# Attention scores and maxima in the row halves of TensorE, maximum rows placed by DMA

## What was changed

A side's 48 rows and its maximum rows now stand in a half of the partitions, side 0 from row 0, side 1 from row 64. Products of a side read the rows of that half alone, and the zeros are gone. A half has four maximum rows, two for each of two pairs of heads, with ones in the keys for the pair's own rows and zeros for the other's. In a slot, a score of one side and a maximum of the other with as many columns are issued in turn. Four transposes (eight before) yield eight maximum rows of 512, ScalarE copies them to a buffer, and two DMAs bring them to their rows; the first score of a group waits for these. Some semaphores in other layers are merged.

```diff
-TOP_AT = SIDES * KS
-STACK_ROWS = TOP_AT + SIDES * 2
+SIDE_AT = 64
+PAIRS = 2
+SCORE_ROWS = KS + 2 * PAIRS
...
-    q_stack = L.sb("q_stack", [STACK_ROWS, B, NH // 2, N], BF16)
-    k_stack = L.sb("k_stack", [STACK_ROWS, SIDES, B, NH // 2, N], BF16)
+    q_stack = L.sb("q_stack", [P, B, NH // 2, N], BF16)
+    k_stack = L.sb("k_stack", [P, B, NH // 2, N], BF16)
...
+    def score_rows(side):
+        return slice(SIDE_AT * side, SIDE_AT * side + SCORE_ROWS)
...
     def keep_top_rows(act, k):
+        act.wait_ge(row_mm, k + 1)
+        upto(act, row_in[k % 2], ROW_IN * (k // 2))
+        nc.scalar.copy(top_rows_turned[:, k % 2, :], shared_bf[0:TOP_ROWS, 0:N]).then_inc(row_ok, 1)
+
+    def place_top_rows(sp, k):
         b, g = divmod(k, GROUPS)
-        act.wait_ge(row_mm, k + 1)
-        nc.scalar.copy(q_stack[TOP_AT:STACK_ROWS, b, group_pairs(g), :], shared_bf[TOP_AT:STACK_ROWS, :].rearrange(
-            "r (j n) -> r j n", n=N)).then_inc(row_ok, 1)
+        sp.wait_ge(row_ok, k + 1)
+        for side in range(SIDES):
+            of_side = top_rows_turned[side * 2 * PAIRS:(side + 1) * 2 * PAIRS, k % 2, :]
+            sp.dma_start(q_stack[top_rows_of(side), b, group_pairs(g), :],
+                          of_side.unsqueeze(1).broadcast_to([2 * PAIRS, PAIRS, N])).then_inc(row_in[k % 2], 16)
...
-    def score(pe, k, i):
+    def score(pe, k, i, m):
...
+        tile, at = (((0, 0),), ((3, 0), (1, P)), ((2, 0), (2, 2 * P)))[kt][m]
+        pair = (g * GH + heads[i::2][m if kt == 2 else 0]) // 2
+        product = nc.tensor.matmul(ps[:, score_bank(k) + i, at:at + N - tile * P],
+                                   k_stack[score_rows(i), b, pair, tile * P:tile * P + P],
+                                   q_stack[score_rows(i), b, pair, tile * P:N], start=True, stop=True)
...
+    def top_product(pe, t, i, m):
         b, n = divmod(t, TOP_SLOTS)
+        qt, head, c = top_unit_parts(n, i)[0][::-1][m]
+        product = nc.tensor.matmul(top_bank(t, i)[:, c:c + (qt + 1) * P],
+                                   q_stack[side_rows(i), b, head // 2, qt * P:qt * P + P],
+                                   k_stack[side_rows(i), b, head // 2, 0:(qt + 1) * P], start=m == 0,
+                                   stop=masks_on_vector(t), skip_group_check=True)
...
     def top_rows(pe, k):
         pe.wait_ge(parts_ok, 2 * (k + 1))
-        for pair in range(GH // 2):
-            for t in range(T):
-                at = pair * N + t * P
-                last = nc.tensor.transpose(shared_bf[TOP_AT:STACK_ROWS, at:at + P], top_parts[:, k % 2, t, :, :, pair],
-                                           core.ident_bf[:, :], tile_position=(0, TOP_AT))
+        for t in range(T):
+            last = nc.tensor.transpose(shared_bf[0:TOP_ROWS, t * P:t * P + P],
+                                       top_parts[:, k % 2, t, :, :, :].rearrange("p s j u -> p (s j u)"),
+                                       core.ident_bf[:, :])
...
-        for i in range(2):
-            if live(t - SCORE_LAG):
-                score(pe, t - SCORE_LAG, i)
-            if live(t):
-                top_products(pe, t, 1 - i)
+        if live(t - SCORE_LAG):
+            for i in range(2):
+                for m in range(products(t)):
+                    score(pe, t - SCORE_LAG, i, m)
+                    if live(t):
+                        top_product(pe, t, 1 - i, m)
+        elif live(t):
+            for m in range(products(t)):
+                for i in (1, 0):
+                    top_product(pe, t, i, m)
...
+            for w, part in LAY_OUT[1]:
+                att.lay_out(sp, 1, w, part)
+                if (w, part) == (0, 1):
+                    att.place_top_rows(sp, 0)
+            for half in range(2):
+                for w in range(2):
+                    att.load_stacks(sp, 1, half, w)
+                att.place_top_rows(sp, 1 + half)
+            for k in range(3, att.PLACED):
+                att.place_top_rows(sp, k)
```

More of the change, by code:

```diff
@@ L742, in causal_attention @@
     top = L.sb("top", [P, T, GROUPS, SIDES, GH // 2])
-    top_parts = L.sb("top_parts", [P, 2, T, SIDES, 2, GH // 2], BF16)
+    top_parts = L.sb("top_parts", [P, 2, T, SIDES, PAIRS, 2], BF16)
+    TOP_ROWS = SIDES * PAIRS * 2
+    top_rows_turned = L.sb("top_rows_turned", [TOP_ROWS, 2, N], BF16)
     group, rsums = a.rearrange("p t d -> p (t d)"), L.sb("rsums", [P, T, GH])
@@ L750, in causal_attention @@
     row_stats, row_mean = L.sb("row_stats", [P, 6]), L.sb("row_mean", [P, 2])
-    row_step_ok, w_o_ok = L.sem("row_step_ok"), L.sem("w_o_ok")
+    w_o_ok = L.sem("w_o_ok")
     ones_ok, future_ok, ones_in = L.sem("ones_ok"), L.sem("future_ok"), L.sem("ones_in")
@@ L763, in causal_attention @@
     row_mm, row_ok = L.sem("row_mm"), L.sem("row_ok")
+    row_in = [L.sem("row_even_in"), L.sem("row_odd_in")]
     score_mm, exp_ok, causal_ok = L.sem("score_mm"), L.sem("exp_ok"), L.sem("causal_ok")
@@ L776, in causal_attention @@
     shared_bf = shared.bitcast(BF16)
-    FIXED_IN = 16 * 3 * SIDES
+    FIXED_IN = 16 * SIDES * PAIRS * 2
+    ROW_IN = 16 * SIDES
     STACK_IN, LAID_IN = 16 * 2 * 2, 16 * PARTS
     def side_rows(side):
-        return slice(KS * side, KS * (side + 1))
+        return slice(SIDE_AT * side, SIDE_AT * side + KS)
+    def score_rows(side):
+        return slice(SIDE_AT * side, SIDE_AT * side + SCORE_ROWS)
     def group_pairs(g):
@@ L786, in top_rows_of, with pair_rows @@
     def top_rows_of(side):
-        return slice(TOP_AT + 2 * side, TOP_AT + 2 * (side + 1))
+        return slice(SIDE_AT * side + KS, SIDE_AT * side + SCORE_ROWS)
+    def pair_rows(side, pair):
+        first = SIDE_AT * side + KS + 2 * pair
+        return slice(first, first + 2)
     def pairs(half):
@@ L799, in load_fixed @@
         for side in range(SIDES):
[L800 to L804, removed]
+            for pair in range(PAIRS):
+                for at, fill in ((pair, ones), (1 - pair, zeros[0:2, 0:N])):
+                    for_pairs = k_stack[pair_rows(side, pair), :, at::PAIRS, :].rearrange("r u h n -> r (u h) n")
+                    sp.dma_start(for_pairs, fill.unsqueeze(1).broadcast_to([2, B * NH // 2 // PAIRS, N])
+                                 ).then_inc(ones_in, 16)
     def lay_out(sp, b, w, part):
@@ L823, in load_stacks @@
         for side in range(SIDES):
-            stack = (q_stack, k_stack[:, side])[w]
+            stack = (q_stack, k_stack)[w]
             sp.dma_start(stack[side_rows(side), b, pairs(half), :], source[2 * half + side]).then_inc(
@@ L915, in split_top @@
         src = top[:, :, g, :, :]
-        first, second = (top_parts[:, k % 2, :, :, part, :] for part in range(2))
+        first, second = (top_parts[:, k % 2, :, :, :, part] for part in range(2))
         nc.vector.tensor_scalar(first, src, -1.0, None, ALU.mult).then_inc(parts_ok, 1)
@@ L937, in centre_out @@
     def centre_out(dve):
[L940 to L943, removed]
+        nc.vector.bn_stats(row_stats[:, :], w_o[:, :]).then_inc(w_o_ok, 1)
+        dve.wait_ge(w_o_ok, 1)
+        nc.vector.bn_aggr(row_mean[:, :], row_stats[:, :]).then_inc(w_o_ok, 1)
+        dve.wait_ge(w_o_ok, 2)
         nc.vector.tensor_scalar(w_o[:, :], w_o[:, :], row_mean[:, 0:1], None, ALU.subtract).then_inc(w_o_ok, 1)
@@ L1059, in score_bank @@
         return BK_MORE if k >= FIRST_MORE and (k - FIRST_MORE) % 2 == 0 else BK_SCORE
-    def score(pe, k, i):
+    def score(pe, k, i, m):
         b, n = divmod(k, TOP_SLOTS)
         g, j = divmod(n, UNITS)
[L1065 to L1070, removed]
-        kt, heads = UNIT[j]
[L1072 to L1078, removed]
+        if m == 0:
+            if j == 0 and i == 0:
+                group = k // UNITS
+                pe.wait_ge(row_in[group % 2], ROW_IN * (group // 2 + 1))
+            if k == FIRST_MORE:
+                tops_read(pe)
+            else:
+                upto(pe, exp_ok, 2 * k + i - (3 if k > FIRST_MORE else 1))
+        kt, heads = UNIT[j]
+        tile, at = (((0, 0),), ((3, 0), (1, P)), ((2, 0), (2, 2 * P)))[kt][m]
[3 more added lines that the diff above has]
+                                   q_stack[score_rows(i), b, pair, tile * P:N], start=True, stop=True)
+        if m == products(k) - 1:
+            product.then_inc(score_mm, 1)
@@ L1080, in top_bank, with products @@
     def top_bank(t, i):
         return ps[:, BK_TOP + t % 2 * 2 + i, :]
-    def top_products(pe, t, i):
+    def products(t):
+        return 1 if t % UNITS < 2 else 2
+    def top_product(pe, t, i, m):
         b, n = divmod(t, TOP_SLOTS)
[L1086 to L1092, removed]
+        qt, head, c = top_unit_parts(n, i)[0][::-1][m]
[3 more added lines that the diff above has]
+                                   stop=masks_on_vector(t), skip_group_check=True)
+        if i == 0 and m == products(t) - 1 and masks_on_vector(t):
+            product.then_inc(top_mm, 1)
@@ L1149, in out @@
     def out(pe, b):
-        pe.wait_ge(w_o_ok, 1)
+        pe.wait_ge(w_o_ok, 3)
```

(37 more changed lines are left out.)

## The program it belongs to

```python
q, k, v = split_heads(x @ Wq.T), split_heads(x @ Wk.T), split_heads(x @ Wv.T)   # 16 heads, 8 features, 512 positions
q, k = _apply_rope(q), _apply_rope(k)
scores = jnp.einsum('bhtd,bhsd->bhts', q, k) * scale
scores = jnp.where(causal[None, None], -jnp.inf, scores)
attn = jax.nn.softmax(scores, axis=-1)
out = jnp.einsum('bhts,bhsd->bhtd', attn, v)
return merge_heads(out) @ Wo.T
```

## Baseline

| | us |
|---|---|
| time, median of 3 runs | 231.83 (230.95 to 233.78) |
| time of the profiled execution | 232.56 |
| span of its slowest core, core 1 | 230.6 |
| TensorE busy | 202.9 (88%) |
| VectorE busy | 164.7 (71%) |
| ScalarE busy | 109.1 (47%) |
| GpSimd busy | 66.9 (29%) |
| scores, line 1075, 128 matmuls | 29.4 |
| maxima, line 1087, 128 matmuls | 28.9 |

### Its profile

How to read it: one execution, slowest core, us unless ns; L and a number is a source line. 1 busy time by engine, 2 the same in 40 slices (tenths; PEclk the granted TensorE clock), 3 DMA queues, 4 the chain that set the end, 5 groups by cost and what they waited for, 6 DMA issues and landing times.

```text
span 230.6 us, 3752 instructions; the slowest of 8 cores (223.6 to 230.6 us)
## 1 busy us (share of the span) xinstructions
PE 202.9 (88%) x1240; PEld 114.7 (50%) x1240; DVE 164.7 (71%) x605; ACT 109.1 (47%) x182; POOL 66.9 (29%) x85
## 2 busy tenths in 40 slices
PE   6698999989889888689999999988798969999991
PEld 2244664754365345344454444733324645479691
DVE  3388488779989678999879888696456971863424
ACT  2134414600163013696886887769722655355400
POOL 5351011113101117433323323245510930071202
PEclk9799999999999999999999999999979997999999
DMA  6787970000045623254000000000000000000101
GB/s 123 183 181 212 178 122 9 0 0 1 0 157 119 191 82 136 97 177 143 3 0 3 1 0 3 0 0 3 3 0 0 3 0 0 0 0 3 46 3 47
DMA packets 12219, 12.83 MB, mean 56 GB/s; under 512 B 1352, under 2 KB 9736, under 8 KB 12200
## 3 DMA queue, kind: packets, MB, share of 16 engines
q1 hardware_dynamic: 11912, 12.52, 21.4%
q10 hardware_dynamic: 288, 0.07, 0.2%
HBM read 7.22 MB, written 3.67 MB: 47 GB/s over the span
## 4 chain that ended last, share of the span: by engine, by line
PE 37%; DVE 9%; ACT 7%; issue 4%; POOLq 0%; POOL 0%; DVEq 0%; ACTq 0%
PE ps L1120 7%; PE ps L1075 6%; PE ps L1608 4%; ACT e_space L1000 4%; PE ps L1087 4%; PE ps L1618 3%; PE ps L1630 2%; PE ps L1590 2%; PE ps L1132 1%; PE ps L1572 1%; DVE moe_top L1395 1%; PE ps L1140 1%; DVE x L950 1%; DVE att_masked L898 1%; ACT att_q_stack L1011 1%
## 5 line engine op out<-in xcount | busy, mean ns | idle before, releaser
L1000 ACT ACTIVATE e_space<-ps 128x512 f32<-128x512 f32 x80 | 43.5, 601 | 9.0 <-PE ps L1075 7.3
L898 DVE CUSTOM_DVE_ANT_0 att_masked<-ps,future 128x384 bf16<-128x384 f32 (+2 forms) x96 | 41.9, 487 | 7.5 <-PE ps L1087 6.2
L975 POOL TENSOR_SCALAR_AFFINE_SELECT e_space<-e_space 128x512 f32<-128x512 f32 (+1 forms) x40 | 21.8, 545 | 46.0 <-ACT e_space L1000 46.0
L1075 PE MATMUL ps<-att_q_stack,att_k_stack 100*128 100x512 bf16 (+3 forms) x128 | 29.4, 304 | 4.6 <-ACT e_space L1000 3.3
L1087 PE MATMUL ps<-att_k_stack,att_q_stack 96*128 96x512 bf16 (+3 forms) x128 | 28.9, 299 | 3.0 <-DMA att_k_stack<-att_laid_out 1.2
L1120 PE MATMUL ps<-e_space,att_v 128*32 128x512 f32 (+3 forms) x256 | 23.1, 456 | 0.0
L1075 PEld LDWEIGHTS ps<-att_q_stack,att_k_stack 100*128 100x128 bf16 x128 | 9.9, 98 | 22.6 <-issue 9.2
L135 PE MATMUL ps<-cos 128*128 128x512 f32 x38 | 16.7, 594 | 0.9 <-DVE late_space L387 0.9
L1496 POOL TENSOR_TENSOR layer_space<-layer_space 128x512 f32<-128x512 f32 x8 | 10.1, 1278 | 22.2 <-DVE layer_space L1423 22.1
L1087 PEld LDWEIGHTS ps<-att_k_stack,att_q_stack 96*128 96x128 bf16 x128 | 11.8, 97 | 8.6 <-issue 2.3
L1395 DVE TENSOR_REDUCE moe_top<-ps 128x1 f32<-128x512 f32 x16 | 10.4, 686 | 5.1 <-PE ps L1559 4.9
(11 more groups left out here) (204 smaller groups left out, 391.1 us busy)
## 6 DMA issues: line engine op xcount, KB each, us to landing
att_k_stack<-prep_space SPq DMA_DIRECT2D x2, 768.0 KB
att_laid_out<-prep_space SPq DMA_DIRECT2D x4, 384.0 KB, 3.2
att_q_stack<-att_laid_out SPq DMA_DIRECT2D x8, 192.0 KB
att_k_stack<-att_laid_out SPq DMA_DIRECT2D x8, 192.0 KB
att_laid_out<-prep_space SPq DMA_DIRECT2D x4, 256.0 KB, 3.4
x<-in_x SPq DMA_DIRECT2D x2, 256.0 KB, 6.6
w<-in_w SPq DMA_DIRECT2D x2, 256.0 KB, 5.7
att_laid_out<-prep_space SPq DMA_DIRECT2D x4, 128.0 KB, 3.0
```

Source lines behind the costliest of these rows:

```text
L898: r = nc.vector.tensor_tensor_reduce(masked[:, i, at:at + w], banks[:, i, at:at + w], future[:, N - w:N], 1.0, LOWEST, ALU.add, ALU.max, t ...
L975: nc.gpsimd.affine_select(blocks, blocks, pattern, ALU.is_ge, 0.0, 0, -1).then_inc(causal_ok, 1)
L1000: nc.scalar.activation(e[:, j, i * N:i * N + N], ps[:, score_bank(k) + i, :], ACT.Exp, scale=DH ** -0.5).then_inc(exp_ok, 1)
L1075: last = nc.tensor.matmul(ps[:, score_bank(k) + i, at:at + N - tile * P], k_stack[:, i, b, pair, tile * P:tile * P + P], q_stack[:, b, pai ...
```

## Measured

Run time went down by 1.3%.

The changed kernel took 229.84 us (median of 9 runs, 228.47 to 230.48). Its time is 0.9874 of the kernel before's, with a 95% interval of 0.9844 to 0.9904: 1.3% faster. The ratio is taken from undisturbed executions of both kernels, so it isn't the ratio of the medians. In a later set of runs the ratio was 0.9904 (0.9866 to 0.9941).

A forecast was written before the change was run, and what follows sets the result against it. TensorE was taken to set the pace, with VectorE close behind and taking over after the change. 231.8 - 4 - 1 - 0.5 + 0.5 = 226.8 us, 8 times in 10 between 223.0 and 231.5.

The forecast's parts named there:

- TensorE sets the pace with 52.8 us of products in single file: From 84 to 156 us, score and maximum products were said to keep TensorE busy 27.7 + 25.1 us, one after another.
- VectorE is close behind: Between 114 and 126 us, VectorE works 5.16 and 5.36 of 6 us, against TensorE's 5.56 and 5.82.
- overlap frees TensorE of up to half of them: From 84 to 156 us, paired products in opposite row halves save up to half of 52.8 us, less where tiles are narrow.
- VectorE takes over: VectorE then sets the pace; its idle time, 1.48 us of 12, would be 5.4 us from 100 to 144 us.
- 4 us of gain from 100 to 144 us: Of VectorE's 5.4 us idle in this stretch, 4 us was expected as gain, since three engines still wait for each other.
- The copy halves and gives 0.5 us: The copy of the maximum rows, 1004 ns, eight times, should about halve and give 0.5 us on the path.
- 1 us behind 144 us: Behind 144 us, where maxima run out and scores stand alone, a further gain of 1 us.
- Nothing in the ten slots of maxima alone: In the first ten slots, VectorE already sets the pace, so no gain was expected.
- 0.5 us lost by rows that come late in the first two groups: The first two groups' row DMAs share their queue with batch 1's stacks, costing 0.5 us.
- nothing in later ones: In later groups, four slots of about 1.8 us lie between rows and their use, so DMA transfers cost nothing.

## Review

### Why the prediction was right in direction and wrong in size

The main cause of the measured outcome: **the change holds two savings that don't add where the groups are steady. The shorter way of a group's maxima to their rows (four transposes for eight, a copy of 0.58 us for 1.00) alone takes a group from 8.95 to 8.30 us, the row halves with the old copy take it to between 8.22 and 8.27 us, and both together take it to about 8.28. And the row halves bring TensorE's clock down to half for 14 to 17 us, which gives part of the gain back.** A group's time is here the gap from one split of row maxima on VectorE to the next; eight groups make seven gaps. In the kernel before with the short copy alone, the time was 0.9843 of the kernel before's (0.9777 to 0.9909), the seven gaps came to 59.5 us on all cores for 62.33, and no clock fell to half there. With row halves and the long copy the ratio was 0.9978 (0.9938 to 1.0018), no gain that can be measured, and the gaps came to 60.2 to 62.7 us. With both, as changed, it was 0.9874 (0.9844 to 0.9904) and the gaps 59.5 to 62.0 us. The ratios are from different sets of runs, and that the short copy alone is faster than both together is not shown, as their intervals overlap.

- *TensorE sets the pace with 52.8 us of products in single file, and VectorE is close behind; overlap frees TensorE of up to half of them, VectorE takes over; 4 us of gain from 100 to 144 us.* VectorE did take over: after, it was busy 5.61 of 6 us where TensorE was busy 4.45. The size failed. Gaps 3 to 6, which fill this stretch, came to 34.8 to 35.5 us for 35.6: a gain of 0.2 to 0.8 us in place of 4. The three steady gaps gained 0.67 us each, and the third group at half clock gave 1.3 to 1.7 us of it back. The 52.8 us were misread too, as they add records that overlap: both kinds of product together kept TensorE busy 38.1 us before and 28.2 after. And the overlap was not needed for the steady gain: with the short copy and whole rows a group took 8.30 us. There TensorE was busy 5.82 to 6.00 of 6 us and VectorE 5.45 to 5.61, so this way ends with TensorE full, at less than 0.1 us from the pace that VectorE sets after the change. By these busy times the two limits lie close together, which is why the savings don't add.
- *The copy halves and gives 0.5 us.* The copy went from 1004 to 575 ns as forecast. Its worth was mis-sized: with the transposes it took the seven gaps from 62.33 to 59.5 us, 2.8 us, when it was the only change. The chain of waits of the kernel before had it in a group's end: transposes, copy, exponential, next score.
- *No term for the clock.* The sum, 226.8 us or 5 us less than before, had none; the measured 0.9874 is some 2.9 us of 230. The granted clock was full in the kernel before in this stretch on seven cores of eight, and I took it as given. After the change it was at the lower of its two levels, 1.2 GHz, on all cores from between 93 and 99 us to between 110 and 113 us. Before it fell, TensorE had slots of maxima alone, with products side by side that used to stand in file. The second group, wholly at half clock, still took 8.10 us, as VectorE set the pace there. The third took 10.04 to 10.45 us; with spare products that held the clock it took 8.22 us, and on two cores whose clock came back early 8.58. So the low clock cost 1.5 to 2.2 us there, and where it fell again near 141 us another 1.5 us (the last gap 11.9 for 10.36). That thinner work loses the clock with whole rows too was shown by the kernel before with half of the columns of the maxima in slots 0 to 9: the clock fell on all cores and the kernel got slower, 233.75 and 234.1 us for 229.97. All these falls are to 0.50. The Trainium skill, "TensorE: Matmul & The Clock Gate", section "What's actually happening", says that "the default state is throttled, and activity releases the throttle"; the falls behind thinner work agree with it, but TensorE's busy time does not tell them apart, as said below.
- *1 us behind 144 us.* It was more where the clock held: the last gap fell from 11.87 to 10.36 us, and from the last split to the end such cores took 72.5 to 72.7 us for 73.5. Here the two savings do add: the last gap was 11.47 us with the short copy alone and 10.85 with row halves and the long copy. Where the clock fell a second time before the last split, the last gap gained nothing.
- *Nothing in the ten slots of maxima alone; 0.5 us lost by rows that come late in the first two groups, nothing in later ones.* The first gap was 6.2 to 6.9 us in the profiled execution and 6.8 to 7.1 in the next, for 6.74, and the second 8.10 as before: nearly nothing, as forecast. The rows of the first two groups did not come late. The only wait for rows, 0.8 us on every core, came behind 154 us, at the last group, where the forecast had none.

Had the clock held, the seven gaps between groups would sum to 57.7 to 58.7 us, 3.7 to 4.6 less than the 62.33 before: 6.21 to 6.77 + 8.10 + 8.22 to 8.58 + 3 x 8.28 + 10.36, each as cores had it whose clock was full for all or most of the group (the second as everywhere). That is an estimate, and that it lies near the 5 us of the forecast is luck, as the terms behind it were others. It was not reached: with the spare products that held the clock the last five gaps did come to 43.4 us for 47.5, but those products filled the slots so far that the first two lost 4.5 us (7.50 + 11.82 for 6.74 + 8.10).

Three things stay open: what the clock goes by, since TensorE's busy time from 90 to 96 us (3.65 and 4.14 of 6 us on the two cores whose clock was full for nearly all of it, and fell right behind) lies near what the kernel before (3.89 to 4.53) and the one with the short copy (3.79 to 4.33) had there at full clock; whether fewer spare products would hold the clock at no price; and what the merged semaphores in other layers are worth, which no run took back alone.

### What to carry to other kernels

Where one engine is close behind the one that sets the pace, look for the cheapest thing on the chain of waits that takes the pace down to about the next engine's; here it was a copy of 1 us on a third engine, and in the steady groups the row halves beyond it were worth almost nothing (8.28 us for 8.30). Busy times of two lines may be added only if their instructions don't overlap; here the sum was 52.8 us and the true time 38.1. Work taken off TensorE can come back as a lower clock in the stretch behind, so a forecast needs a line for the granted clock of every stretch that gets thinner. Gaps between the same instruction of successive groups, on all cores, show such give and take where the total hides it.

### What the runs showed of the hardware that was not expected

- The clock fell to half behind a stretch in which TensorE was never idle for long (busy 3.65 of 6 us on the slowest core, and on every core no idle time over 0.74 us in the 8 us before the fall); the kernel before, with the same maxima in file and idle times of up to 0.82 us from 88 to 100 us, kept it on seven of eight.
- A granted clock of 0.81 stood on all cores of the changed kernel's first profiled execution between 72 and 94 us, at the same time on the cores of a die (4 to 7: 72 to 84 us), in the second one on none, in three later kernels' on some. On six of these cores it stood between 20 and 39 us as well, long before the change acts on TensorE. It comes with the execution and not with the change. The Trainium skill, "TensorE: Matmul & The Clock Gate", section "Seeing it yourself", names a peak-current limit that takes a whole die to 13/16 of the clock; 0.81 on all cores of one die at once agrees, but in the kernel before with the short copy two cores of a die had it near 80 us and the other two had not.
- Weight loads of half the rows are hardly shorter: at full clock those of 48 and 52 rows took 94 ns each, those of 96 and 100 rows 97 ns each.
